# Gathered patch taps of a vision tower: all copies on ScalarE, three operations per half chunk, in place of GpSimd

## The chip, the cores and the metric

The kernel runs on one core of a Trainium2 chip. The metric is the device time of one execution in microseconds (us), as the median of several runs. The engines are named as in the profile: PE is TensorE's matmul side (PEld its weight loads), DVE is VectorE, ACT is ScalarE, POOL is GpSimd, SP is SyncE, which here only issues transfers.

## What is computed

32 images of 64 x 1000 numbers go through one block of a vision tower. In the reference (cut):

```python
p = _unfold(x, 64, 25, 64, 12)                 # 82 patches per image, 25 columns wide, one every 12
h = gelu(einsum('bnk,kd->bnd', p, weight) + bias, approximate=False)
h = concatenate([cls_tok, h], axis=1)          # 83 tokens of 64 channels
h = h + attention1(layernorm(h))               # 8 heads, mixed with a positional softmax
z = layernorm(h); z = z + attention2(rmsnorm(z))   # causal, rotary, 4 query heads on 2 key heads
h = h + z + moe(rmsnorm(z))                    # router, top 2 of 8 experts, hidden 170
```

A patch takes every one of 64 rows and 25 columns. The columns are called taps here: tap o of patch n is column 12 n + o of the image.

## The kernel before

The images are worked in 8 chunks of 4 (`G = 4`). A chunk is loaded in two halves of 2 images. Both halves go through the one buffer `xs`: its lower 64 partitions hold the image, its upper 64 the same shifted by one column, so that a matmul with 128 rows takes two taps at once. The first half of chunk 0 uses `xs` and the second a borrowed buffer.

**The taps.** A copy gathers them from `xs` into `xe` (128 x 7 tap pairs x 4 images x 83 columns): six tap pairs in one operation of 128 x 996 elements that reads with a step of 12 elements, and the last pair in one of 128 x 166. For chunk 0 ACT does it; for chunks 1 to 7 POOL does, in `gather_taps` (L1395 and L1396). Then `patch` (L527) runs 14 matmuls over `xe` into the bank `pM`, in four parts; `embed` on ACT evicts the result to `emb`, `tokens` transposes it and ACT applies the gelu, which gives `res`.

**Waits around it.** A copy waits for the load of its half (`ld_x`) and for the end of the previous chunk's patch matmuls (`patch_ps`), since `xe` has one buffer. `patch` waits for all copies of its chunk (`xe_done`). The load of the next half (`load` on SP) waits for the copy of the half before it, since `xs` has one buffer.

**The rest of a chunk.** The norms' steps are split: moments on DVE, root, centring and scaling on POOL (`ln_y`, `ln_xc`, `ln_yn`), the rounded high part on ACT and the low part on POOL (`ln_ysp`), a transpose on PE and its eviction `xt` on ACT. First attention: `queries` (hi on ACT, qk on DVE), `spread_k1` (kb, two halves of four copies each on ACT), and for each of four images `s1` (scores), the maxima (`nm`) on DVE, their high and low parts (a cast and a subtraction, L1089 and L1091, `mx`), a transpose of these on PE (`mt1`, L619), `qm` on DVE, the transposed scores `st1`, the exponential `ex` on ACT, the product with the values `av1`, evicted as `avt` on ACT. The second attention has the same steps, `s2` to `av2`. The experts are 12 tiles a chunk: `gate` and `up` on PE, tanh (`th`) on ACT, `gb` and `hid` on DVE, `down` on PE.

**What sets the order.** Each engine works through a written list of steps, one list for each engine (`TENSOR_ORDER`, `SCALAR_ORDER`, `VECTOR_ORDER`, `GPSIMD_ORDER`, `SYNC_ORDER`), by the function `pipeline`. A word such as `taps.2.1` is a step with its chunk and its part. Steps of up to four chunks are interleaved, and every engine works strictly in its list's order.

Of the kernel before, what the change touches and what calls it, by code (L numbers as in the profile page):

```python
# [63 lines left out]
patch.0.0 patch.0.1 patch.0.2 patch.0.3 tokens.0 xt1.0 values1.0 queries.0.0 queries.0.1 queries.0.2 queries.0.3  # L64
s1.0.0 position.0 s1.0.1 mt1.0.0 s1.0.2 patch.1.0 st1.0.0 mt1.0.1 patch.1.1 patch.1.2 s1.0.3 patch.1.3 mt1.0.2
st1.0.1 av1.0.0 mt1.0.3 st1.0.2 tokens.1 av1.0.1 st1.0.3 av1.0.2 av1.0.3 patch.2.0 patch.2.1 patch.2.2 patch.2.3
yt1.0 xt1.1 values1.1 queries.1.0 queries.1.1 position.1 queries.1.2 queries.1.3 proj1a.0 proj1b.0 tokens.2 s1.1.0
s1.1.1 xt2.0 mt1.1.0 s1.1.2 p2a.0 st1.1.0 p2b.0 mt1.1.1 xt1.2 mt1.1.2 av1.1.0 st1.1.1 rst.0.0 rst.0.1 st1.1.2
rst.0.2 av1.1.1 s1.1.3 values1.2 av1.1.2 s2.0.0 patch.3.0 s2.0.1 mt2.0.0 st2.0.0 mt2.0.1 s2.0.2 mt1.1.3 patch.3.1
st2.0.1 st1.1.3 av2.0.0 mt2.0.2 patch.3.2 queries.2.0 s2.0.3 queries.2.1 av2.0.1 st2.0.2 queries.2.2 av1.1.3  # L70
queries.2.3 patch.3.3 av2.0.2 yt1.1 mt2.0.3 position.2 s1.2.0 st2.0.3 av2.0.3 s1.2.1 proj1a.1 yt2.0 proj1b.1
proj2a.0 s1.2.2 proj2b.0 tokens.3 mt1.2.0 mt1.2.1 st1.2.0 patch.4.0 patch.4.1 patch.4.2 patch.4.3 mt1.2.2 s1.2.3
av1.2.0 xt2.1 st1.2.1 p2a.1 st1.2.2 av1.2.1 xt3.0 av1.2.2 logits.0 mt1.2.3 gate.0.0 p2b.1 st1.2.3 gate.0.1 av1.2.3
up.0.0 yt1.2 xt1.3 gate.0.2 rst.1.0 up.0.1 rst.1.1 gate.0.3 wtt.0 up.0.2 wb.0.0 rst.1.2 wb.0.1 gate.0.4 wb.0.2
up.0.3 queries.3.0 gate.0.5 s2.1.0 down.0.0 s2.1.1 gate.0.6 proj1a.2 up.0.4 mt2.1.0 queries.3.1 proj1b.2 gate.0.7
wb.0.3 s2.1.2 mt2.1.1 values1.3 up.0.5 st2.1.0 gate.0.8 position.3 s2.1.3 up.0.6 gate.0.9 mt2.1.2 tokens.4 st2.1.1
queries.3.2 up.0.7 down.0.1 queries.3.3 up.0.8 av2.1.0 st2.1.2 gate.0.10 patch.5.0 up.0.9 down.0.2 av2.1.1 patch.5.1
mt2.1.3 up.0.10 gate.0.11 patch.5.2 up.0.11 av2.1.2 st2.1.3 patch.5.3 s1.3.0 av2.1.3 down.0.3 yt2.1 xt2.2 s1.3.1
proj2a.1 mt1.3.0 proj2b.1 st1.3.0 mt1.3.1 s1.3.2 p2a.2 sum.0 p2b.2 av1.3.0 st1.3.1 xt1.4 mt1.3.2 s1.3.3 xt3.1
logits.1 gate.1.0 av1.3.1 st1.3.2 rst.2.0 up.1.0 gate.1.1 av1.3.2 values1.4 rst.2.1 rst.2.2 up.1.1 mt1.3.3 gate.1.2  # L80
s2.2.0 up.1.2 wtt.1 s2.2.1 gate.1.3 mt2.2.0 st1.3.3 s2.2.2 wb.1.0 up.1.3 gate.1.4 queries.4.0 mt2.2.1 st2.2.0 up.1.4
wb.1.1 gate.1.5 st2.2.1 wb.1.2 queries.4.1 av2.2.0 s2.2.3 gate.1.6 up.1.5 down.1.0 queries.4.2 mt2.2.2 gate.1.7
up.1.6 wb.1.3 queries.4.3 av2.2.1 st2.2.2 up.1.7 gate.1.8 mt2.2.3 down.1.1 gate.1.9 st2.2.3 av2.2.2 up.1.8 av1.3.3
gate.1.10 up.1.9 down.1.2 up.1.10 s1.4.0 gate.1.11 up.1.11 yt1.3 av2.2.3 position.4 s1.4.1 yt2.2 down.1.3 proj2a.2
mt1.4.0 proj2b.2 st1.4.0 proj1a.3 mt1.4.1 proj1b.3 st1.4.1 tokens.5 s1.4.2 av1.4.0 sum.1 s1.4.3 xt3.2 av1.4.1
logits.2 gate.2.0 mt1.4.2 up.2.0 gate.2.1 xt2.3 st1.4.2 gate.2.2 p2a.3 up.2.1 av1.4.2 p2b.3 gate.2.3 wtt.2 xt1.5
up.2.2 gate.2.4 mt1.4.3 wb.2.0 up.2.3 wb.2.1 rst.3.0 up.2.4 wb.2.2 gate.2.5 st1.4.3 down.2.0 queries.5.0 up.2.5
gate.2.6 rst.3.1 wb.2.3 queries.5.1 up.2.6 rst.3.2 gate.2.7 queries.5.2 down.2.1 up.2.7 gate.2.8 s2.3.0 queries.5.3
values1.5 av1.4.3 s2.3.1 up.2.8 gate.2.9 patch.6.0 mt2.3.0 down.2.2 s2.3.2 gate.2.10 yt1.4 patch.6.1 mt2.3.1 st2.3.0
up.2.9 patch.6.2 av2.3.0 patch.6.3 up.2.10 s2.3.3 gate.2.11 mt2.3.2 s1.5.0 proj1a.4 st2.3.1 up.2.11 proj1b.4 av2.3.1  # L90
st2.3.2 mt2.3.3 s1.5.1 position.5 st2.3.3 av2.3.2 s1.5.2 av2.3.3 tokens.6 yt2.3 s1.5.3 down.2.3 proj2a.3 mt1.5.0
proj2b.3 st1.5.0 xt2.4 mt1.5.1 p2a.4 sum.2 mt1.5.2 p2b.4 st1.5.1 xt3.3 av1.5.0 logits.3 gate.3.0 mt1.5.3 st1.5.2
av1.5.1 rst.4.0 up.3.0 av1.5.2 st1.5.3 rst.4.1 gate.3.1 rst.4.2 av1.5.3 up.3.1 gate.3.2 yt1.5 up.3.2 s2.4.0 wtt.3
xt1.6 wb.3.0 gate.3.3 queries.6.0 s2.4.1 queries.6.1 proj1a.5 mt2.4.0 wb.3.1 st2.4.0 gate.3.4 mt2.4.1 proj1b.5
s2.4.2 wb.3.2 queries.6.2 up.3.3 av2.4.0 st2.4.1 values1.6 down.3.0 gate.3.5 queries.6.3 up.3.4 mt2.4.2 position.6
gate.3.6 av2.4.1 s2.4.3 up.3.5 wb.3.3 xt2.5 gate.3.7 st2.4.2 p2a.5 up.3.6 mt2.4.3 gate.3.8 down.3.1 up.3.7 st2.4.3
p2b.5 av2.4.2 gate.3.9 s1.6.0 av2.4.3 up.3.8 yt2.4 s1.6.1 down.3.2 gate.3.10 mt1.6.0 proj2a.4 up.3.9 rst.5.0 rst.5.1
st1.6.0 proj2b.4 gate.3.11 rst.5.2 s1.6.2 patch.7.0 up.3.10 patch.7.1 patch.7.2 up.3.11 patch.7.3 s2.5.0 av1.6.0
down.3.3 mt1.6.1 s2.5.1 s1.6.3 xt3.4 mt2.5.0 sum.3 mt1.6.2 logits.4 gate.4.0 mt2.5.1 st2.5.0 up.4.0 st1.6.1 s2.5.2
gate.4.1 tokens.7 st2.5.1 gate.4.2 av2.5.0 av1.6.1 st1.6.2 up.4.1 av2.5.1 s2.5.3 wtt.4 av1.6.2 wb.4.0 gate.4.3  # L100
up.4.2 wb.4.1 mt2.5.2 gate.4.4 mt2.5.3 st2.5.2 up.4.3 wb.4.2 mt1.6.3 st2.5.3 gate.4.5 up.4.4 st1.6.3 xt1.7 up.4.5
gate.4.6 av2.5.2 down.4.0 queries.7.0 av2.5.3 queries.7.1 up.4.6 gate.4.7 yt2.5 values1.7 up.4.7 queries.7.2
gate.4.8 wb.4.3 queries.7.3 proj2a.5 av1.6.3 up.4.8 proj2b.5 gate.4.9 down.4.1 up.4.9 yt1.6 position.7 up.4.10
gate.4.10 s1.7.0 down.4.2 xt3.5 s1.7.1 proj1a.6 gate.4.11 logits.5 up.4.11 gate.5.0 proj1b.6 mt1.7.0 up.5.0 down.4.3
s1.7.2 sum.4 wtt.5 mt1.7.1 gate.5.1 st1.7.0 wb.5.0 up.5.1 gate.5.2 wb.5.1 mt1.7.2 st1.7.1 up.5.2 wb.5.2 gate.5.3
av1.7.0 st1.7.2 up.5.3 gate.5.4 xt2.6 down.5.0 gate.5.5 up.5.4 p2a.6 s1.7.3 av1.7.1 gate.5.6 up.5.5 p2b.6 av1.7.2
wb.5.3 gate.5.7 up.5.6 mt1.7.3 down.5.1 up.5.7 gate.5.8 st1.7.3 up.5.8 rst.6.0 rst.6.1 gate.5.9 rst.6.2 up.5.9
down.5.2 s2.6.0 av1.7.3 gate.5.10 s2.6.1 yt1.7 s2.6.2 mt2.6.0 gate.5.11 up.5.10 st2.6.0 mt2.6.1 st2.6.1 av2.6.0
# [1547 lines left out]
```

## Time and profile before

| | |
|---|---|
| runs | 535.57, 536.63, 536.67 us; median 536.63 |
| the profiled execution | 534.73 us, its span 532.8 us |
| mean granted PE clock | 0.815 |
| busy | PE 80%, PEld 60%, DVE 65%, ACT 48%, POOL 34% |

The span is what the trace covers; the rest of the execution's time lies around it. A granted clock of 1.00 is 2.4 GHz on PE, 0.50 is 1.2 GHz.

### The profile page before, as it was taken

The numbers are of one execution on the slowest core, as the hardware profiler recorded it, in microseconds if no ns is written. First come the engines' busy times: TensorE is split into PE (matmuls) and PEld (weight loads), VectorE is DVE, ScalarE is ACT, GpSimd is POOL, SyncE is SP. The second block draws the span as 40 slices with busy tenths as digits, with TensorE's granted clock in tenths as the row PEclk, the third lists the DMA queues.
The fourth block names the chain that finished last, engine by engine and source line by source line (L and its number), as shares of the span: only waits on it lengthen the run. The fifth ranks groups of instructions, "written<-read, shape, count | busy, mean of one in ns | idle before, by whom it ended". The sixth has DMA issues, their size and how long they took to land. (4 is left out here: it accounts for less than half of the span.)

```text
span 532.8 us, 9773 instructions
## 1 busy us (share of the span) xinstructions
PE 423.9 (80%) x3160; PEld 320.6 (60%) x3160; DVE 346.5 (65%) x1037; ACT 255.4 (48%) x592; POOL 181.2 (34%) x226
## 2 busy tenths in 40 slices
...
PEclk9985757568896998699659979979897995579787
...
GB/s 205 169 54 95 66 112 167 1 78 1 84 74 70 86 1 81 5 1 2 8 1 1 1 83 4 79 1 8 2 0 4 6 1 1 8 1 1 6 1 6
...
## 3 DMA queue, kind: packets, MB, share of 16 engines
...
## 5 line engine op out<-in xcount | busy, mean ns | idle before, releaser
L1017 ACT ACTIVATE th<-pG 114x336 f32<-114x336 f32 x96 | 43.0, 448 | 54.7 <-PE pG L500 53.2
L527 PE MATMUL pM<-xe,wp 128*128 128x332 f32 x112 | 43.5, 530 | 26.4 <-ACT xe L810 24.1
L1285 DVE TENSOR_TENSOR hid<-gb,pU 114x336 f32<-114x336 f32 x96 | 48.0, 500 | 18.7 <-PE pU L500 9.3
L1277 DVE SCALAR_TENSOR_TENSOR gb<-th,pG 114x336 f32<-114x336 f32 x96 | 47.8, 498 | 16.1 <-ACT th L1017 15.7
L500 PE MATMUL pG<-xt,wh 128*114 128x336 f32 x96 | 40.5, 422 | 8.4 <-DVE gb L1277 8.2
L527 PEld LDWEIGHTS pM<-xe,wp 128*128 128x128 f32 x112 | 24.6, 233 | 35.9 <-issue 28.6
L1395 POOL COPY xe<-xs 128x996 f32<-128x996 f32 x14 | 27.2, 1946 | 51.7 <-PE pM L527 30.6
L500 PE MATMUL pU<-xt,wh 128*114 128x336 f32 x96 | 42.6, 444 | 2.3 <-DVE hid L1285 2.0
L1409 POOL TENSOR_TENSOR ln_y<-ln_v,minus_half 83x4 f32<-83x4 f32 (+1 forms) x16 | 22.0, 1373 | 52.6 <-DVE ln_v L1175 34.6
L810 ACT ACTIVATE kb<-qk 32x332 fp32r<-32x332 f32 (+1 forms) x80 | 38.0, 475 | 1.1 <-DVE qk L1070 0.2
L1078 DVE TENSOR_REDUCE nm<-pS 83x8 f32<-83x664 f32 x32 | 27.0, 843 | 17.0 <-PE pS L500 16.6
L500 PE MATMUL pA<-ex,v 128*32 128x84 f32 x768 | 31.3, 274 | 4.5 <-ACT avt L810 2.2
L500 PE MATMUL pG<-xt,wl 128*114 128x336 f32 x96 | 34.5, 359 | 0.0
L500 PE MATMUL pU<-xt,wl 128*114 128x336 f32 x96 | 34.1, 355 | 0.0
L500 PE MATMUL pS<-qm,kb 128*83 128x84 f32 x256 | 31.2, 283 | 3.0 <-ACT ex L919 2.6
L500 PE MATMUL pM<-wh,xt 128*83 128x96 f32 (+3 forms) x128 | 27.0, 265 | 6.2 <-ACT xt L810 4.8
L500 PEld LDWEIGHTS pS<-qm,kb 128*83 128x83 f32 x256 | 28.5, 192 | 5.7 <-issue 4.6
L919 ACT ACTIVATE ex<-pS 83x672 f32<-83x672 f32 x32 | 23.2, 726 | 17.9 <-PE pS L500 17.4
L619 PE MATMUL pA<-cs,mx 83*128 83x83 f32 x128 | 23.0, 266 | 9.1 <-DVE mx L1091 6.7
L500 PEld LDWEIGHTS pM<-wh,xt 128*83 128x83 f32 x128 | 23.7, 188 | 9.9 <-ACT xt L810 6.9
L500 PE MATMUL pS<-kb,qk 128*83 128x336 f32 x64 | 20.2, 403 | 11.1 <-ACT kb L810 8.5
L500 PEld LDWEIGHTS pA<-ex,v 128*32 128x32 f32 x768 | 17.3, 122 | 18.6 <-issue 11.7
...
## 6 DMA issues: line engine op xcount, KB each, us to landing
...
```

The source lines that it names most:

```text
L500: return nc.tensor.matmul(o, l, r, start=start, stop=stop)
L527: last = nc.tensor.matmul(pM[:, 0:G * NB], wp[:, k].rearrange("p a c -> p (a c)"), xe[:, k].rearrange("p b n -> p (b n)"), start=k == 0, s ...
L619: last = nc.tensor.transpose(pA[:, t * TP:t * TP + T], mx[:, b % 2, t].bitcast(F), ident[0:T, 0:T])
L810: return nc.scalar.activation(o, i, ACT.Copy)
L919: nc.scalar.activation(dst, src, ACT.Exp, scale=scale).then_inc(a["ex_done"], 1)
L1017: nc.scalar.activation(th[:, :], pG[0:HT_ROWS, 0:GT], ACT.Tanh, scale=0.5).then_inc(th_done, 1)
L1078: V.tensor_reduce(nm[:, b % 2, :], scores, AX, ALU.max, negate=True).then_inc(a["nm_done"], 1)
L1277: V.scalar_tensor_tensor(gb[:, k % 3, :], th[:, :], 1.0, pG[0:HT_ROWS, 0:GT], ALU.add, ALU.mult).then_inc(gb_done, 1)
L1285: V.tensor_tensor(hid[:, k % 6, :], gb[:, k % 3, :], pU[0:HT_ROWS, 0:GT], ALU.mult).then_inc(hid_done, 1)
L1395: P.tensor_copy(xe[:, 0:HALF, 2 * half:2 * half + 2], taps(xs)).then_inc(xe_done, 1)
L1409: P.tensor_tensor(n["y"][:, :], n["v"][:, :], bc(minus_half[:, :], [T, n["v"].shape[1]]), ALU.pow).then_inc(n["root"], 1)
```

## The change

`gather_taps` leaves POOL, and ACT makes the copies of all chunks. The long copy of six tap pairs is cut into two of three pairs (128 x 498 elements each); with the last pair a half chunk has three operations, which are steps of their own in `SCALAR_ORDER` (`taps.c.half.part`), so that other steps may stand between them. The counts that wait for `xe_done` follow (3 a half chunk, 6 a chunk). All five lists are written anew.

```diff
-        def taps(images):
-            return images[:, :, 0:SW * NB + SW].rearrange("p b (n o) -> p b n o", o=SW)[:, :, 0:NB, 0:2 * HALF:2] \
+        def taps(images, part):
+            return images[:, :, 0:SW * NB + SW].rearrange("p b (n o) -> p b n o", o=SW)[:, :, 0:NB, SW // 2 * part:SW // 2 * part + SW // 2:2] \
                 .rearrange("p b n o -> p o b n")
...
-                    sp.wait_ge(xe_done, 2 * (2 * c + half))
+                    sp.wait_ge(xe_done, 3 * (2 * c + half))
...
-                    pe.wait_ge(xe_done, 4 * c + 4)
+                    pe.wait_ge(xe_done, 6 * c + 6)
...
         def _(act):
-            def gather_taps(c, half):
-                if later(c):
-                    return
-                act.wait_ge(ld_x[half], 32)
-                images = first_half if half else xs
-                copy(xe[:, 0:HALF, 2 * half:2 * half + 2], taps(images)).then_inc(xe_done, 1)
-                copy(xe[:, HALF, 2 * half:2 * half + 2], last_tap(images)).then_inc(xe_done, 1)
+            def gather_taps(c, half, part):
+                if part == 0:
+                    act.wait_ge(ld_x[half], 32 * c + 32)
+                    if later(c):
+                        act.wait_ge(patch_ps, c)
+                images = first_half if half and not later(c) else xs
+                pair = slice(2 * half, 2 * half + 2)
+                if part < 2:
+                    copy(xe[:, 3 * part:3 * part + 3, pair], taps(images, part)).then_inc(xe_done, 1)
+                else:
+                    copy(xe[:, HALF, pair], last_tap(images)).then_inc(xe_done, 1)
...
         def _(pool):
-            def gather_taps(c, half):
-                if c == 0:
-                    return
-                pool.wait_ge(ld_x[half], 32 * c + 32)
-                pool.wait_ge(patch_ps, c)
-                P.tensor_copy(xe[:, 0:HALF, 2 * half:2 * half + 2], taps(xs)).then_inc(xe_done, 1)
-                P.tensor_copy(xe[:, HALF, 2 * half:2 * half + 2], last_tap(xs)).then_inc(xe_done, 1)
...
 GPSIMD_ORDER
-ln1.0 ln1_out.0 taps.1.0 taps.1.1 taps.2.0 position.0 ln1.1 taps.2.1 ln1_out.1 taps.3.0 position.1 ln2.0 ln2_out.0
+ln1.0 position.0 ln1_out.0 ln1.1 ln1_out.1 position.1 ln2.0 ln2_out.0 ln1.2 ln1_out.2 rope.0 rope_low.0 position.2
```

What the new lists move is shown at three places. First ACT in chunk 0, from the eviction of the first norm's transpose (`xt`) to the first exponential (`ex`). `xe` are the taps, `v` and `pv` evictions of the values and of the positional product. Before:

```order
L810 ACTIVATE ln_ysp<-ln_yn 83x4x64
L810 ACTIVATE xt<-pM 128x4x83
L875 ACTIVATE hi<-pS 128x336 x2
L875 ACTIVATE hi<-pS,cs 128x336
L810 ACTIVATE v<-pM 83x32x8
L875 ACTIVATE hi<-pS,cs 128x336
L810 ACTIVATE kb<-qk 32x4x83 x8
L810 ACTIVATE pv<-pM 83x256
```

And of the change:

```order
L814 ACTIVATE xe<-xs 128x3x166 x2
L814 ACTIVATE xe<-xs 128x166
L814 ACTIVATE xt<-pM 128x4x83
L883 ACTIVATE hi<-pS 128x336 x2
L814 ACTIVATE v<-pM 83x32x8
L814 ACTIVATE pv<-pM 83x256
L883 ACTIVATE hi<-pS,cs 128x336
L814 ACTIVATE kb<-qk 32x4x83 x4
L883 ACTIVATE hi<-pS,cs 128x336
L814 ACTIVATE xe<-xs 128x3x166 x2
L814 ACTIVATE xe<-xs 128x166
L814 ACTIVATE kb<-qk 32x4x83 x4
```

Both halves of chunk 1's taps now stand here, one ahead of `xt`, one between the two halves of `kb`; `pv` has moved ahead of the third and fourth `hi`.

Second, ACT where chunk 3's patches are embedded (`emb`), between the two halves of chunk 2's `kb`. Before:

```order
L810 ACTIVATE kb<-qk 32x4x83 x4
L810 ACTIVATE avt<-pA 128x84
L810 ACTIVATE emb<-pM 64x4x82
L828 ACTIVATE emb<-pM,ch 64x4x82
L810 ACTIVATE kb<-qk 32x4x83 x4
L919 ACTIVATE ex<-pT 83x336
L810 ACTIVATE pv<-pM 83x256
```

And of the change:

```order
L814 ACTIVATE kb<-qk 32x4x83 x4
L814 ACTIVATE xe<-xs 128x3x166 x2
L814 ACTIVATE xe<-xs 128x166
L814 ACTIVATE emb<-pM 64x4x82
L836 ACTIVATE emb<-pM,ch 64x4x82
L927 ACTIVATE ex<-pT 83x336
L814 ACTIVATE avt<-pA 128x84
L814 ACTIVATE kb<-qk 32x4x83 x4
```

The taps of chunk 4's first half stand ahead of the embedding, and an exponential ahead of the second half of `kb`.

Third, POOL where chunk 7's second half was gathered, between the second norm's low part and the rotary sum (`rp`). Before:

```order
L1430 TENSOR_TENSOR zz<-ln_xc,ln_y 83x256
L1402 TENSOR_TENSOR ln_ysp<-ln_yn,ln_ysp 83x4x64
L1395 COPY xe<-xs 128x6x166
L1396 COPY xe<-xs 128x166
L1460 TENSOR_TENSOR rp<-rp 83x384
```

And of the change:

```order
L1429 TENSOR_TENSOR zz<-ln_xc,ln_y 83x256
L1401 TENSOR_TENSOR ln_ysp<-ln_yn,ln_ysp 83x4x64
L1459 TENSOR_TENSOR rp<-rp 83x384
L1497 TENSOR_TENSOR ysum<-yw 128x336
L1466 TENSOR_TENSOR rs<-rp,rph 83x4x4x16
```

The two copies are gone from POOL; on ACT that chunk's taps stand one by one between other steps.

## Rows read from the trace of the kernel before

**Rows 1.** The page: busy time of each engine, and the PE clock in 40 slices.
```profile
PE 423.9 (80%) x3160; PEld 320.6 (60%) x3160; DVE 346.5 (65%) x1037; ACT 255.4 (48%) x592; POOL 181.2 (34%) x226
...
PEclk9985757568896998699659979979897995579787
```

**Rows 2.** Busy us by stretch: PE, PEld, DVE, ACT, POOL, granted clock, DMA share, GB/s.
```profile
0.00:100.00 100.00, 48.19 (x282) 36.35 (x282) 42.79 (x109) 37.77 (x68) 45.93 (x50) 0.74 0.52 116
100.00:400.00 300.00, 272.56 (x2210) 210.93 (x2209) 222.82 (x678) 174.05 (x414) 107.63 (x138) 0.85 0.14 30
400.00:532.80 132.80, 103.14 (x672) 73.36 (x671) 80.84 (x252) 43.62 (x112) 27.67 (x40) 0.78 0.02 4
```

**Rows 3.** Instructions on tile xe: duration ns min/median/max, first and last start.
```profile
L1395 POOL COPY xe<-xs x14: 1905/1942/1987, 38.6 to 345.8; 128x996 f32<-128x996 f32 x14
L1396 POOL COPY xe<-xs x14: 459/469/1830, 40.5 to 347.7; 128x166 f32<-128x166 f32 x14
L810 ACT ACTIVATE xe<-xs x2: 478/1201/1924, 19.4 to 21.2; 128x996 f32<-128x996 f32 x1, 128x166 f32<-128x166 f32 x1
```

**Rows 4.** Timeline of DVE: start us, length us, instruction, idle before it.
```profile
54.20 0.17 DVE L1089 CAST mx<-nm 83x8 fp32r<-83x8 f32 x1
...
62.76 1.62 DVE L1089 CAST mx<-nm 83x8 fp32r<-83x8 f32 x1
...
84.09 1.64 DVE L1151 TENSOR_TENSOR den<-den,pos_s 83x32 f32<-83x32 f32 x1
...
131.65 1.56 DVE L1089 CAST mx<-nm 83x4 fp32r<-83x4 f32 x1
...
165.80 1.83 DVE L1138 TENSOR_TENSOR den<-den,pos_s 83x32 f32<-83x32 f32 x1
...
201.00 1.03 DVE L1089 CAST mx<-nm 83x8 fp32r<-83x8 f32 x1
...
345.62 2.56 DVE L1089 CAST mx<-nm 83x8 fp32r<-83x8 f32 x1
```

**Rows 5.** Timeline of POOL beside the last of them.
```profile
345.82 1.92 POOL L1395 COPY xe<-xs 128x996 f32<-128x996 f32 x1
```

**Rows 6.** Timeline of PE: matmuls that it stood idle before, and for whom.
```profile
64.85 0.36 PE L619 MATMUL pA<-cs,mx 83*128 83x83 f32 x2 [0.91 <-DVE mx L1091]
...
76.15 5.86 PE L527 MATMUL pM<-xe,wp 128*128 128x332 f32 x14 [2.33 <-POOL xe L1396]
...
133.67 0.36 PE L619 MATMUL pA<-cs,mx 83*128 83x83 f32 x2 [0.72 <-DVE mx L1091]
...
202.49 0.54 PE L619 MATMUL pA<-cs,mx 83*128 83x83 f32 x2 [1.32 <-DVE mx L1091]
...
348.44 0.36 PE L619 MATMUL pA<-cs,mx 83*128 83x83 f32 x2 [1.80 <-DVE mx L1091]
```

**Rows 7.** Timeline up to 100 us: POOL's wait for a load, first scores of chunks 0, 1.
```profile
48.48 1.93 POOL L1395 COPY xe<-xs 128x996 f32<-128x996 f32 x1 [7.55 <-DMA xs<-in_x]
...
49.47 0.85 PE L500 MATMUL pS<-kb,qk 128*83 128x336 f32 x2 [4.62 <-ACT kb L810]
...
96.53 0.85 PE L500 MATMUL pS<-kb,qk 128*83 128x336 f32 x2 [3.44 <-ACT kb L810]
```

**Rows 8.** Timeline of PE and ACT around the end of chunk 3's patches.
```profile
130.40 0.72 PE L527 MATMUL pM<-xe,wp 128*128 128x332 f32 x2
...
134.13 1.93 ACT L810 ACTIVATE kb<-qk 32x332 fp32r<-32x332 f32 x4
...
136.12 0.54 PE L500 MATMUL pS<-kb,qk 128*83 128x336 f32 x2 [0.40 <-ACT kb L810]
```

**Rows 9.** Three stretches at the lower clock, columns as in rows 2.
```profile
202.40:205.90 3.50, 3.41 (x23) 3.37 (x23) 1.80 (x5) 0.27 (x1) 2.20 (x4) 0.51 0.61 141
349.20:356.10 6.90, 6.90 (x34) 5.94 (x33) 4.21 (x11) 3.80 (x9) 2.83 (x4) 0.51 0.01 2
438.00:472.10 34.10, 26.39 (x143) 20.32 (x142) 16.54 (x64) 9.53 (x26) 11.20 (x16) 0.50 0.01 3
```

More of the change, by code:

```diff
@@ L63 @@
 TENSOR_ORDER = """
[L64 to L108, printed above, removed]
@@ L114 @@
-gate.6.11 proj2b.7 up.6.11 down.6.3 sum.6 xt3.7 logits.7 gate.7.0 gate.7.1 up.7.0 gate.7.2 up.7.1 up.7.2 gate.7.3
-wtt.7 up.7.3 gate.7.4 wb.7.0 up.7.4 wb.7.1 gate.7.5 up.7.5 wb.7.2 gate.7.6 down.7.0 up.7.6 gate.7.7 wb.7.3 up.7.7
-gate.7.8 down.7.1 up.7.8 gate.7.9 up.7.9 gate.7.10 down.7.2 up.7.10 gate.7.11 up.7.11 down.7.3 sum.7
+patch.0.0 patch.0.1 patch.0.2 patch.0.3 tokens.0 xt1.0 queries.0.0 values1.0 queries.0.1 queries.0.2 position.0
+queries.0.3 s1.0.0 patch.1.0 s1.0.1 patch.1.1 s1.0.2 mt1.0.0 patch.1.2 st1.0.0 patch.1.3 mt1.0.1 mt1.0.2 av1.0.0
```

251 lines of the change are left out of this document (150 added, 101 removed).

## The prediction

> **What bounds the kernel now.** I read the busy line and the clock digits of the page first [rows 1]: TensorE (PE) is busy 80% of the span, VectorE (DVE) 65%, ScalarE (ACT) 48%, GpSimd (POOL) 34%. So PE is what everything is packed around, and time is lost in only two ways: PE stands idle, or PE works at the lower of its two clocks. The table by stretches says where [rows 2]. Up to 100 us PE is idle for 51.8 us (24 of them before the first patch matmul). From 100 to 400 us, 272.6 of 300 us are busy, so only 27.4 us of idle time are left to win or to spoil. The tail from 400 us has 29.7 us idle, at a mean granted clock of 0.78. All gathered taps of chunks 1 to 7 are copied before 348 us, so whatever the change does, it does before that; the tail can change only by its slightly different order and by its clock.
>
> The removed work comes next [rows 3]: POOL does 14 pairs of copies, 1.94 and 0.47 us each, some 34 us in all. ACT has done the same pair for chunk 0: 1.92 and 0.48 us. So on its own the copy is no faster on ACT.
>
> What the copies do to others shows on DVE [rows 4]. The cast of 8 elements that begins each maximum's split takes 0.17 us when nothing disturbs it. The same cast takes 1.62, 1.56, 1.03 and 2.56 us at 62.8, 131.7, 201.0 and 345.6 us, and small SBUF products take 1.64 and 1.83 us instead of 0.19. Each of the six lies beside a long POOL copy; the last, for one, spans the copy of 345.82 to 347.74 and ends 0.44 us after it, when the short copy is running [rows 4, 5]. DVE and POOL hold each other up, one whole instruction at a time. Four times the wait reaches PE: it stands idle 0.91, 0.72, 1.32 and 1.80 us until the second half of that very split is there, and once, at 76.15 us, 2.33 us for the POOL copy itself [rows 6].
>
> **Skill.** The Trainium skill, "SBUF — State Buffer", section "Who interferes with whom", says that DVE and GpSimd share a pair of ports as an exclusive lock held for the whole instruction, while ScalarE never waits on anyone. The trace agrees for the six rows above. By that rule all of the DVE waits caused by the copies vanish, which is the first rival below, priced there from rows.
>
> **The change, part by part.**
> *Length of the copies on ACT.* Two points, 996 elements in 1.924 us and 166 in 0.478 us [rows 3], give 1.74 ns an element and 0.19 us fixed, so half of the long copy (498) takes 1.06 us. A half chunk is 1.06 + 1.06 + 0.48 = 2.6 us, about 2.4 from start to start. For 14 half chunks ACT gets 34 to 36 us: its busy time goes from 255 to about 291 us, and POOL's from 181 to about 146. For chunk 0 the split costs about 0.1 us a half, 0.2 us in the path to the first patch matmul.
>
> *DVE released, 100 to 348 us.* The gaps of 1.32 and 1.80 us go: −3.1 us. The PE clock fell to 0.5 just after each [rows 9]; 3.5 and 6.9 us were spent there. Matmul pairs of 336 columns need 0.56 us at 1.2 GHz and 0.31 at 2.4, but much other work is not bound by the stream; I take 40% as what the low clock costs, 4 us, and count half, since the clock may fall at another place: −2.0 us. Smaller releases (1.83 us at 165.8 and the like) meet a DVE that is 74% busy here, and shorten it by some 5 us of which little is waited for: −1.0 us.
>
> *Up to 100 us.* POOL is replaced by ACT in places that PE waits on. I follow ACT's new order with the lengths of the trace. The copy for chunk 1, half 0, stands in front of the eviction of xt and delays it 0.9 us. The second half stands between the two halves of the kb copies (1.93 us each), and the pv eviction stands before the third hi. The first scores, before at 49.47 [rows 7], come at about 54.7: 0.9 + 2.4 + some 1.9 for the serial steps. But PE has then done the position matmuls (2.2 us) and interleaves the patch matmuls earlier, so patch 1 ends about 2.1 us later than before, at 64.2. Behind it is a chain that both kernels have: copy 2.0 waits for patch 1, load 2.1 for that copy, and a load takes 7.5 us to land [rows 7]. Patch 2 starts at 64.3 + 2.4 + 7.6 + 2.4 = 76.7 instead of 76.15: +0.6, and the 2.33 us of idle stay. Then the released DVE gives 1.8 us at 84 us [rows 4], copy 3.0 ahead of the pv eviction takes 1.0 back, and the gelu of chunk 2 (with its table load 2.1 us) now stands behind the second kb half, not before it. I get the scores of chunk 1 at about 95.6 where they were at 96.53 [rows 7]: −0.9 us.
>
> *Chunk 4's first half, 131 to 139 us.* Its three operations stand ahead of the embedding's eviction and of the second kb half (1.93 us), and they too wait for the end of patch 3, at 131.1, which comes before the first kb half is through (133.0). The second kb half ended at 136.06 and the scores began at 136.12; now 2.4 us of copies, and an exp and an eviction (some 0.6 us), stand ahead of it as well, and the scores come at about 139.0 [rows 8]. PE has then done a transposed score and a value product (1.3 us) which it did afterwards before. Net +1.6 us, with the 0.72 us gap already inside.
>
> *Chunks 5 to 7, 150 to 348 us.* Six half chunks, 15.6 us of ACT, cut in pieces of at most 1.06 us between evictions and tanhs. ACT is 58% busy between 100 and 400 us [rows 2], PE 91%. Bounds: nothing if each piece lies in ACT's idle time; 15.6 us if each holds PE up in full. The nearest row is that of chunk 4, where 2.4 us cost 1.6, but that is one block, ahead of a wait; here most are single pieces. I take +2.0 us, a third of a microsecond a half chunk.
>
> Sum: +0.2 − 0.9 + 1.6 − 3.1 − 2.0 − 1.0 + 2.0 = −3.2 us, rounded to −3.5 for POOL's own steps (norms, rope), which no longer queue behind a copy of 2.4 us. The profiled execution took 534.73 us (span 532.8, 1.9 around it) and gives 531.2; the median of the runs, 536.63, lies 1.9 above it, and I forecast 533.0.
>
> **The rivals.** (1) *No lock is left and DVE matters more than I count.* The six rows alone hold 9 us of DVE time above the undisturbed lengths, and DVE is the second busiest engine where PE is packed. If the search has turned them into earlier releases throughout, the gain is 3.5 us and 5 to 9 more: 524 to 528. For it: four of six reached PE. Against: the other two didn't visibly. Chance 0.20.
> (2) *ACT in front of PE, slower.* Place: the six half chunks from 150 us on, and chunk 4's second half. ACT works in order, and a tap copy that waits for a load or for the patch matmuls holds the tanh and exp behind it. If each of the seven costs what chunk 4's first half costs (1.6 us), that is 11.2 us instead of 2.0, 9.2 more: about 542. It decides from 0.8 us a half chunk on, where the sum is zero. For it: the measured 96 tanhs are waited for by DVE and PE. Against: pieces of 1 us and 42% of ACT idle. Chance 0.22.
> (3) *The clock.* PE spends 34.1 us at 0.5 from 438 us on [rows 9] in nearly the same order in both kernels. A further such stretch of 20 us elsewhere costs 20 × 0.4 = 8 us (541 us), one saved gives as much (525). Chance 0.08 for the costly side; the other I count in rival 1.
> (4) *No change to be measured.* Gains and exposures cancel to within 0.2%, 535.6 to 537.7 us. 0.2% is about what a measurement of this kernel can tell from no change. Chance 0.12.
> My own forecast, 530 to 535.5 us, has 0.38.
>
> **How the numbers follow.** Faster: 0.38 + 0.20 = 0.58. Same 0.12. Slower: 0.22 + 0.08 = 0.30. The range reaches down to the larger release (524) and up to where rival 2 costs most of its price (541), leaving about 0.1 on each side: 524 to 541. The likeliest case alone would be 530 to 535.5.
>
> **What would show it.** In the profile after: ACT tap copies of about 1.06 us for 128x498; no cast of the maxima beyond some 0.5 us, except beside other POOL work; no PE gaps before the mt transposes like the four above; POOL near 146 us and ACT near 291 us busy; scores of chunk 0 near 54 to 55 us, patch 2 near 76.7, and scores of chunk 2 near 139 us with PE idle ahead of them. The forecast is wrong if PE's idle time from 100 to 400 us grows above 27 us because of waits on ACT, if the casts stay long, or if the time at the low clock changes by more than 10 us.

## The result, and the profile after

| | before | after |
|---|---|---|
| runs side by side on one chip | 531.92 to 536.67 us, 4 runs; median 536.10 | 513.45 to 518.93 us, 4 runs; median **513.87** |
| ratio, with its 95% interval | | **0.9671** (0.9573 to 0.9769) |
| the profiled execution | 534.73 us, span 532.8 | 514.21 us, span 512.1 |

The kernel is 3.3% faster. The forecast was 533.0 us, and its range of 524 to 541 does not hold the result. A ratio here leaves out executions more than 1.5% above the fastest of their kernel; a median is over all of them.

The page after the change answers to [rows 1]: busy time by engine, and the granted PE clock in 40 slices.

```profile
span 512.1 us, 9789 instructions
PE 402.5 (79%) x3160; PEld 300.7 (59%) x3160; DVE 330.7 (65%) x1037; ACT 284.7 (56%) x636; POOL 145.8 (28%) x198
...
PEclk9985757558799999999789999999699996589697
```

PE was idle for 532.8 − 423.9 = 108.9 us before and is idle for 512.1 − 402.5 = 109.6 us now. **All 21 us come out of PE's busy time**, with the same 3160 matmuls: PE does the same work at a higher granted clock. At a mean clock of c the share of time at the lower level is 2 (1 − c): 0.37 of 532.8 us before, 197 us, and 0.272 of 512.1 us after, 139 us. 58 us less of it gave 21.4 us, 0.37 us for each. This does not hang on the two profiled executions: over all executions with a clock on record the kernel before had 0.790 to 0.835, the changed kernel 0.845 to 0.864.

The windows show where. They are cut at the same work, not at the same time: the first tanh of the experts of chunk 0 is at 157.3 us in both traces, the first of chunk 4 at 366.0 us before and at 347.1 after. Columns as in [rows 2]; first the kernel before, then after.

```profile
0.00:157.30 157.30, 96.49 (x686) 73.40 (x687) 75.59 (x201) 67.26 (x134) 67.47 (x73) 0.76 0.43 94
...
157.30:366.00 208.70, 193.90 (x1536) 151.07 (x1536) 161.79 (x498) 120.26 (x292) 77.64 (x101) 0.85 0.13 27
366.00:532.80 166.80, 133.49 (x942) 96.17 (x939) 109.07 (x339) 67.93 (x168) 36.12 (x52) 0.82 0.02 4
```

```profile
0.00:157.30 157.30, 97.66 (x687) 73.91 (x688) 66.99 (x199) 86.50 (x160) 45.85 (x56) 0.75 0.43 94
...
157.30:347.10 189.80, 173.66 (x1539) 133.56 (x1538) 156.71 (x503) 131.59 (x311) 63.31 (x89) 0.97 0.15 30
347.10:512.10 165.00, 131.19 (x938) 93.18 (x936) 106.96 (x337) 66.59 (x166) 36.66 (x53) 0.85 0.02 4
```

Nothing is won up to 157.3 us. In the middle the same work takes 18.9 us less: PE busy −20.2, PE idle +1.3 (14.8 to 16.1), the clock up from 0.85 to 0.97. The tail gives 1.8 us, again PE busy time.

The instructions on tile xe after the change answer to [rows 3] (duration ns min/median/max, first and last start).

```profile
L814 ACT ACTIVATE xe<-xs x45: 474/1064/1110, 19.4 to 334.7; 128x498 f32<-128x498 f32 x30, 128x166 f32<-128x166 f32 x15
L814 ACT ACTIVATE xe<-v x3: 473/1058/1066, 21.7 to 23.6; 128x498 f32<-128x498 f32 x2, 128x166 f32<-128x166 f32 x1
```

Of PE's timeline after the change, the waits that answer to [rows 6 to 8]; in brackets the idle time before the matmul, and for whom.

```profile
54.41 0.57 PE L504 MATMUL pS<-kb,qk 128*83 128x336 f32 x1 [7.44 <-ACT kb L814]
...
76.75 0.92 PE L531 MATMUL pM<-xe,wp 128*128 128x332 f32 x1 [1.47 <-ACT xe L814]
...
97.14 0.57 PE L504 MATMUL pS<-kb,qk 128*83 128x336 f32 x1 [1.70 <-ACT kb L814]
...
134.10 0.46 PE L504 MATMUL pM<-v,pos_t 128*83 128x32 f32 x2 [1.77 <-ACT emb L836]
...
201.94 0.33 PE L564 MATMUL pM<-cs,ln_ysp 83*128 83x83 f32 x2 [0.98 <-DVE rp L1191]
```

The clock beside two places of [rows 9]: the stretch after 202 us that was at 0.51 is at full clock, and the long one in the tail has shrunk from 34.1 to 23.9 us.

```profile
202.00:205.40 3.40, 3.01 (x50) 2.59 (x54) 1.56 (x5) 2.66 (x9) 2.12 (x4) 1.00 0.00 0
...
427.50:451.40 23.90, 18.71 (x98) 16.21 (x97) 12.24 (x43) 8.24 (x22) 7.04 (x11) 0.50 0.02 5
```

On DVE, no cast of the maxima takes more than 0.66 us now ([rows 4]: up to 2.56).

### The profile page after: what moved, and what is told of

Same layout as the page of the kernel before. It is cut to its first block and busy times, and to the rows that moved or that the text cites. A ratio compares the mean times of both kernels' runs of the same rounds, so it can differ in the third digit from the quotient of the medians.

```text
span 512.1 us, 9789 instructions
## 1 busy us (share of the span) xinstructions
PE 402.5 (79%) x3160; PEld 300.7 (59%) x3160; DVE 330.7 (65%) x1037; ACT 284.7 (56%) x636; POOL 145.8 (28%) x198
## 5 line engine op out<-in xcount | busy, mean ns | idle before, releaser
L504 PE MATMUL pU<-xt,wh 128*114 128x336 f32 x96 | 39.7, 413 | 2.8 <-DVE hid L1293 2.5
L814 ACT ACTIVATE xe<-xs 128x498 f32<-128x498 f32 (+1 forms) x45 | 37.8, 881 | 0.1
L504 PE MATMUL pA<-ex,v 128*32 128x84 f32 x768 | 29.1, 258 | 5.3 <-ACT avt L814 2.9
L504 PE MATMUL pU<-xt,wl 128*114 128x336 f32 x96 | 32.5, 339 | 0.0
L504 PE MATMUL pG<-xt,wl 128*114 128x336 f32 x96 | 32.5, 338 | 0.0
L927 ACT ACTIVATE ex<-pS 83x672 f32<-83x672 f32 x32 | 23.2, 725 | 16.1 <-PE pS L504 15.8
L1078 DVE SCALAR_TENSOR_TENSOR qk<-hi,cs,pS 128x336 fp32r<-128x336 f32 x32 | 17.6, 560 | 19.6 <-ACT hi L883 19.5
L504 PE MATMUL pS<-qm,kb 128*83 128x84 f32 x256 | 28.4, 269 | 2.2 <-DVE nm L1086 1.5
L504 PEld LDWEIGHTS pS<-qm,kb 128*83 128x83 f32 x256 | 26.3, 179 | 5.0 <-issue 2.3
L1450 POOL TENSOR_TENSOR resb<-res,sm 83x256 f32<-83x256 f32 x8 | 5.8, 728 | 79.9 <-DVE h L1174 79.9
L814 ACT ACTIVATE avt<-pA 128x168 f32<-128x168 f32 (+1 forms) x64 | 17.3, 270 | 19.2 <-PE pA L504 18.7
## 6 DMA issues: line engine op xcount, KB each, us to landing
v<-in_x SPq DMA_DIRECT2D x1, 500.0 KB, 10.5
```

The costliest lines, as they stand in the source:

```text
L504: return nc.tensor.matmul(o, l, r, start=start, stop=stop)
L814: return nc.scalar.activation(o, i, ACT.Copy)
L927: nc.scalar.activation(dst, src, ACT.Exp, scale=scale).then_inc(a["ex_done"], 1)
L1078: V.scalar_tensor_tensor(qk1[:, t], hi[:, t % 2].bitcast(F), cs[:, HMASK + t // 2:HMASK + t // 2 + 1], pS[:, t % 2, 0:GT], ALU.mult, ALU.a ...
```

## The experiments

The theory: GpSimd's copies hold DVE up; PE then stands once for 1 to 2.5 us, and after that works at 1.2 GHz for 3 to 30 us, which costs more than the gap. The rivals: the new order alone does it; ACT's copies are better for their cut; the span follows the pauses themselves and the clock is an accident. Twelve kernels ran in three groups, each group on one chip beside the kernel before.

| kernel | median us (runs) | ratio, interval | span | PE busy | PE idle | clock |
|---|---|---|---|---|---|---|
| before | 537.67, 536.65, 537.36 by group | 1 | 532.8 | 423.9 | 108.9 | 0.815 |
| after, again | 518.28 (6) | 0.9685 (0.9607 to 0.9764) | 511.2 | 402.0 | 109.2 | 0.864 |
| new order, POOL copies | 537.47 (4) | | 531.3 | 417.7 | 113.6 | 0.827 |
| old order, ACT copies | 531.04 (10) | 0.9946 (0.9901 to 0.9990) | 529.0 | 409.2 | 119.8 | 0.843 |
| before, tiny copies | 521.56 (4) | | 511.2 | 405.7 | 105.5 | 0.854 |
| after + unused POOL copies | 530.62 (10) | 0.9891 (0.9845 to 0.9937) | 531.0 | 415.9 | 115.1 | 0.837 |
| after + unused POOL fills | 520.21 (4) | 0.9702 (0.9633 to 0.9771) | 515.9 | 403.5 | 112.4 | 0.862 |
| after, tiny copies | 503.68 (4) | 0.9374 (0.9320 to 0.9428) | 502.5 | 400.1 | 102.4 | 0.872 |
| after, long copy uncut | 522.69 (4) | 0.9749 (0.9689 to 0.9809) | 521.1 | 413.0 | 108.1 | 0.834 |
| after + pauses at 158, 201 us | 534.04 (4) | 0.9925 (0.9843 to 1.0006) | 527.8 | 416.1 | 111.7 | 0.836 |
| after + pause at 198 us | 532.71 (4) | | 531.4 | 421.4 | 110.0 | 0.822 |
| after + pauses at 104 us | 525.69 (10) | 0.9706 (0.9657 to 0.9755) | 529.1 | 418.1 | 111.0 | 0.826 |
| chunk 1's copies on POOL | 512.68 (6) | 0.9581 (0.9525 to 0.9636) | 514.1 | 407.5 | 106.6 | 0.855 |

Span, PE busy and clock are those of the profiled execution; idle is span less busy. Three kernels have no ratio on record; for them only medians and single executions can be compared.

**The changed kernel once more.**

> The changed kernel once more, unaltered, beside the three others on one chip, as the base that they are measured from. Both theories: a ratio to the kernel before of 0.957 to 0.977, that is 509 to 524 us. If its time at the low granted clock again lies near 142 us (199 before) and its idle TensorE time near 110 us, the gain is one of the clock; if another execution shows a long low stretch after 200 us and still takes 514 us, that reading falls.

As expected: 0.9685, clock 0.864, idle 109.2. Its six executions have spans of 511.2 to 522.0 us at clocks of 0.864 to 0.845. The same instructions differ by 11 us between executions, and the clock goes with it. By 2 (1 − c) that is 139 and 162 us at the lower level: 0.47 us for each.

### Which part of the change: the order, the engine, the cut

**New order, copies on POOL.** All lists of the new kernel; the two operations per half chunk are POOL's at their old places among its norms.

```diff
             def gather_taps(c, half):
-                if part == 0:
-                    act.wait_ge(ld_x[half], 32 * c + 32)
...
+                P.tensor_copy(xe[:, 0:HALF, 2 * half:2 * half + 2], taps(xs)).then_inc(xe_done, 1)
+                P.tensor_copy(xe[:, HALF, 2 * half:2 * half + 2], last_tap(xs)).then_inc(xe_done, 1)
```

> The new lists on all engines, but the copies of chunks 1 to 7 back on GpSimd, two operations a half chunk, each behind the step it stood behind in the old list. Theory A (the engine: the copies hold VectorE by the shared ports, PE is starved in single longer gaps, and the clock falls after them): most of the gain is lost, 528 to 536 us, time at the low clock back near 190 us. Rival B (the newly searched orders carry the gain, whichever engine copies): stays near 514 to 520 us, low clock near 145 us. Rival C (chance: any reshuffling moves the clock episodes): anything between, with no relation to the long casts.

537.47 us, beside 537.67 for the kernel before: the order alone gives nothing that can be told (530.02 to 541.72 us in four executions, beside 531.14 to 546.51). Its timeline shows a hold again: the held product, POOL's copy beside it, and PE behind both. From 207 to 232 us its mean clock is 0.52.

```profile
203.30 0.16 DVE L1087 CAST mx<-nm 83x8 fp32r<-83x8 f32 x1
203.50 3.13 DVE L1089 TENSOR_TENSOR mx<-nm,mx 83x8 fp32r<-83x8 f32 x1
...
204.70 1.90 POOL L1393 COPY xe<-xs 128x996 f32<-128x996 f32 x1
...
206.69 0.36 PE L617 MATMUL pA<-cs,mx 83*128 83x83 f32 x2 [2.38 <-DVE mx L1089]
```

**Old order, copies on ACT.** The lists of before for PE, DVE, POOL and the rest of ACT (SP has the new list); ACT's copies in three pieces, each behind the step that it follows in the new list.

```diff
-spread_k1.0.0 spread_k1.0.1 position.0 st1.0.0 av1.0.0 st1.0.1 embed.1 tokens.1
+spread_k1.0.0 spread_k1.0.1 position.0 st1.0.0 taps.2.0.0 taps.2.0.1 taps.2.0.2 av1.0.0 st1.0.1 embed.1 tokens.1
```

> The old lists of PE, VectorE and GpSimd, and of ScalarE but for the copies, which are made by ScalarE in three operations, each behind the step that it stands behind in the new list (SyncE's list is the new one). Theory A (the engine): most of the gain is there, 515 to 522 us, low clock near 150 us. Rival B (the orders): 532 to 540 us, because the order was not searched for ScalarE's added 35 us. Rival C (chance): anything between.

531.04 us, a ratio of 0.9946, far from the 515 to 522 us of theory A. The engine alone gives 3 us by the ratio, 6 to 7 by the medians. Against before, PE busy falls by 14.7 us (the clock, 0.815 to 0.843), but 10.9 us of it come back as idle time, as in this wait for ACT:

```profile
139.42 0.33 PE L619 MATMUL pA<-cs,mx 83*128 83x83 f32 x2 [2.70 <-ACT avt L810]
```

So the parts don't add: about 0 for the order, 3 to 7 for the engine, 17 to 22 for both. The new lists remove idle time that ACT's copies expose in the old ones (119.8 against 109.6 us).

**The long copy uncut.**

```diff
-                if part < 2:
-                    copy(xe[:, 3 * part:3 * part + 3, pair], taps(images, part)).then_inc(xe_done, 1)
-                else:
+                if part == 0:
+                    copy(xe[:, 0:HALF, pair], taps(images)).then_inc(xe_done, 2)
+                elif part == 2:
```

> The changed kernel with the long copy whole again (128x996 in 1.92 us) at the place of its first part, so two operations a half chunk. If cutting it matters, because tanh and exp waiting behind 1.9 us instead of 1.06 leave PE idle and let the clock fall, 518 to 528 us; if not, 512 to 517 us.

522.69 us. PE idles *less* than in the changed kernel (108.1 against 109.6) and the span is 9 us longer, since PE is busy 10.5 us more. After 204.7 us the clock stands low for 17.1 us, where the changed kernel keeps it; the same window of both, uncut first:

```profile
204.70:221.80 17.10, 15.67 (x107) 14.07 (x108) 9.81 (x38) 7.68 (x20) 1.59 (x4) 0.50 0.00 1
```

```profile
204.70:221.80 17.10, 14.89 (x146) 11.68 (x144) 14.42 (x51) 11.69 (x32) 1.48 (x4) 1.00 0.01 2
```

107 matmuls in one, 146 in the other. Yet the gap ahead is the same: PE stands 0.98 us at 202.43 in the uncut kernel and 0.98 us at 201.94 in the changed one, which keeps its clock. So the length of the last gap doesn't decide it alone. The ratios, 0.9749 and 0.9685, have intervals that overlap, so a gain of the cut is likely but not shown.

### What a copy costs at all

**Before, with tiny copies.** Both copies of chunks 1 to 7 move one column; the rest of the gather is left out.

```diff
-                P.tensor_copy(xe[:, 0:HALF, 2 * half:2 * half + 2], taps(xs)).then_inc(xe_done, 1)
+                P.tensor_copy(xe[:, 0, 2 * half:2 * half + 1, 0:1], xs[:, 0:1, 0:1]).then_inc(xe_done, 1)
```

> The kernel before in all its orders, but each of GpSimd's copies for chunks 1 to 7 is cut to a single column of 128 elements, so that the later chunks compute on chunk 0's patches (part of the computation is left out). It takes the copies' length and their hold on VectorE away without giving ScalarE anything. Theory A (the hold and what the clock makes of it): 512 to 522 us, the four long casts at 0.2 us, low clock near 150 us. Rival B (orders): only the five gaps of 7 us go, 527 to 531 us, low clock near 190 us.

521.56 us: POOL's copies cost 16 us in the old order, by the medians. Between the profiled executions it is 21.6 us, 3.4 of PE idle time and 18.2 of PE busy time. That split rests on one execution: the profiled one, at a clock of 0.854, was the fastest of four, and the three others were at 0.824 to 0.827, with spans near 520 us. By 2 (1 − c) these had 180 to 183 us at the lower level, 14 to 17 less than before; at 0.37 us for each that is some 6 of their 13 us, so the clock may be only half of it there.

**After, with tiny copies.** ACT's copies of chunks 1 to 7 move one column, the rest of the gather is left out.

```diff
-                if part < 2:
+                if later(c):
+                    copy(xe[:, 3 * part, 2 * half:2 * half + 1, 0:1], xs[:, 0:1, 0:1]).then_inc(xe_done, 1)
+                elif part < 2:
```

> The changed kernel, but ScalarE's copies for chunks 1 to 7 are cut to one column of 64 to 128 elements (later chunks compute on chunk 0's patches; part of the computation is left out). It prices ScalarE's 34 us of copies in the new orders. Theory A (they are hidden from 150 us on, exposed a little up to then by the load chain): 506 to 513 us. Rival (they are on PE's path throughout): 495 to 503 us.

503.68 us, against 513.87 and 518.28 for the changed kernel, between the two ranges that were expected. ACT's copies still cost 10 us or more (16 by the ratios), and in the profiled executions all of it is early: the patches of chunk 2 start at 71.75 us, not at 76.75, the first tanh of chunk 0 comes at 147.7 us, not at 157.3, and PE idles 7 us less over the span.

```profile
71.75 1.47 PE L531 MATMUL pM<-xe,wp 128*128 128x332 f32 x2
```

From that tanh on both take 354.8 us, so the copies of the later chunks are hidden. With tiny copies, then the changed kernel:

```profile
147.70:502.50 354.80, 305.55 (x2484) 226.82 (x2482) 264.97 (x840) 188.17 (x476) 101.05 (x143) 0.91 0.08 18
```

```profile
157.30:512.10 354.80, 304.85 (x2475) 226.74 (x2473) 263.67 (x839) 198.18 (x477) 99.97 (x142) 0.91 0.09 18
```

### Who holds whom

**Unused copies on POOL, in the changed kernel.** For chunks 5 to 7, at the places in POOL's list where the kernel before has its copies, POOL copies constants into a dead buffer. They wait for no load, and nothing waits for them.

```diff
+            def idle_copies(c, half):
+                if c < 5:
+                    return
...
+                P.tensor_copy(ws[:, 0:12 * NB].rearrange("p (o n) -> p o n", o=12), by_column)
+                P.tensor_copy(ws[:, 12 * NB:14 * NB].rearrange("p (o n) -> p o n", o=2), by_column[:, 0:2, :])
```

> The changed kernel plus copies on GpSimd that nobody uses, as long as the old ones (128x996 and 128x166, step of 12 elements), for chunks 5 to 7 at the places in GpSimd's list where the old copies stood; they read the constants and write a buffer that is no longer used. Theory A: VectorE's casts beside them grow to 1 to 2.5 us again, PE gets gaps of 1 to 2 us between 160 and 350 us, clock episodes come back there, 518 to 530 us. Rival B: the new orders bear them, 514 to 517 us.

530.62 us, 12 to 17 us above the changed kernel (11 by the ratios): most of the gain is gone, though POOL has nothing to deliver. Three small DVE operations and the copies beside them, then PE and its clock:

```profile
157.44 3.29 DVE L1245 TENSOR_TENSOR rt<-rt,rsm 83x32 f32<-83x32 f32 x1
...
158.73 1.94 POOL L1404 COPY ws<-cs 128x996 f32<-128x996 f32 x1
...
166.70 1.95 POOL L1404 COPY ws<-cs 128x996 f32<-128x996 f32 x1
...
166.87 2.24 DVE L1147 TENSOR_TENSOR den<-den,pos_s 83x32 f32<-83x32 f32 x1
...
201.86 3.13 DVE L1100 TENSOR_TENSOR mx<-nm,mx 83x8 fp32r<-83x8 f32 x1
...
205.05 0.54 PE L624 MATMUL pA<-cs,mx 83*128 83x83 f32 x2 [2.38 <-DVE mx L1100]
```

Two windows there, columns as in [rows 2]:

```profile
200.00:204.00 4.00, 2.28 (x24) 1.91 (x22) 3.73 (x6) 1.34 (x3) 2.18 (x3) 1.00 0.00 0
204.00:231.20 27.20, 24.46 (x172) 22.09 (x173) 15.78 (x49) 12.14 (x28) 7.00 (x11) 0.50 0.00 1
```

At 203.5 us PE stands still, at 204 its clock falls to 1.2 GHz and stays there for 27.2 us.

**The same with fills.** The two copies are replaced by two fills (1.43 and 0.58 us), which write SBUF and read none of it.

```diff
+                P.memset(ws[:, 0:1600], 0.0)
+                P.memset(ws[:, 1600:NSPLIT], 0.0)
```

> As the run with unused GpSimd copies, but with two fills of 1600 and 576 numbers in the place of each pair, about 2 us, which write the unused buffer and read nothing. GpSimd is as busy and as late. If the copies did harm through VectorE's hold (a product of two SBUF operands is held by a GpSimd operation that reads), the two long products (3.3 and 3.1 us) are short again and the time is 514 to 520 us, with only a cast held here and there. If it was GpSimd's own lateness, it is 526 to 532 us as with the copies.

520.21 us, a ratio of 0.9702 beside 0.9685 for the changed kernel and 0.9891 with the copies: fills of POOL, 2 us each pair, cost nothing that can be told. So it is not POOL's lateness. The trace says which operations they hold: the same product that a copy held for 2.24 us passes in 0.19 beside a fill, but a cast and a tensor_scalar are held.

```profile
166.13 1.44 POOL L1403 MEMSET ws<- 128x1600 f32 x1
...
166.31 0.19 DVE L1147 TENSOR_TENSOR den<-den,pos_s 83x32 f32<-83x32 f32 x1
...
199.48 2.12 DVE L1224 TENSOR_SCALAR rms_v<-rms_a 83x4 f32<-83x4 f32 x1
199.62 1.44 POOL L1403 MEMSET ws<- 128x1600 f32 x1
...
335.05 2.25 DVE L1098 CAST mx<-nm 83x8 fp32r<-83x8 f32 x1
335.31 1.44 POOL L1403 MEMSET ws<- 128x1600 f32 x1
```

The Trainium skill, "SBUF — State Buffer", section "Who interferes with whom", states just this split: a DVE instruction with two SBUF inputs contends with a GpSimd instruction that reads SBUF and not with one that only writes, while cast and tensor_scalar have modes that take the shared ports, in which they contend with GpSimd. The rows agree.

### What a gap costs, and where

**Two pauses of DVE**, no POOL work. One is right behind `probabilities.0`, one right behind `mx1.3.1`, where the copies above had held DVE; each is two reductions over 1036 numbers into a spare tile.

```diff
+            def pause(n):
+                for i in range(2):
+                    V.tensor_reduce(spare[:, 2 * n + i:2 * n + i + 1], cs[:, 0:CEND].rearrange("p (a n) -> p a n", a=1), AX, ALU.max)
```

> The changed kernel, with VectorE held up twice by work of its own that nobody uses, two maxima over 1036 numbers of the constants (about 2.4 us together), once where the unused GpSimd copy of the earlier run held a product of the router for 3.3 us (near 158 us), once where it held the low part of a maximum for 3.1 us (near 197 us). GpSimd does nothing new. If two such holds are what cost those 16 us, by their own length (some 5 us) and by the clock episodes that follow, 524 to 531 us. If GpSimd's lateness or its six copies together did it, the pauses cost at most their own length: 515 to 519 us.

534.04 us, above the 524 to 531 that the theory expected: 4.7 us of DVE work in two places give most of the gain back (0.9925). PE idle grows by 2.1 us, PE busy by 13.6. PE's two gaps, and a window with the clock behind the second:

```profile
161.83 0.41 PE L504 MATMUL pG<-xt,wh 128*114 128x336 f32 x1 [2.16 <-DVE gb L1285]
...
204.21 0.34 PE L504 MATMUL pM<-wh,xt 128*83 128x96 f32 x1 [1.75 <-ACT v2n L814]
```

```profile
204.10:228.00 23.90, 22.01 (x155) 19.51 (x155) 13.41 (x44) 12.36 (x29) 4.86 (x9) 0.50 0.00 1
```

**One pause**, the one at 198 us (`pause.0` behind `mx1.3.1`).

```diff
-mx1.3.1 rms.1 p2a.2 mt1.3.1
+mx1.3.1 pause.0 rms.1 p2a.2 mt1.3.1
```

> The changed kernel with one pause of VectorE, two reductions over 1036 numbers (2 x 1.216 us by the run with two pauses), put right behind the maximum of chunk 1's third tile, at about 198 us. Clock theory: TensorE stands once for 2 to 2.5 us near 201 us, the granted clock falls behind it for 17 to 27 us, and the price is the 2.4 us or less of the pause and about 0.37 us for each us at the low clock: 6 to 12 us, so 520 to 526 us. Rival (the span follows the length of the pause alone, on the path): at most 2.5 us, 514 to 516.5 us, and no further stretch at the low clock. A third outcome would be that one gap does not do it and both are needed: the clock stays up, and the time is as in the rival.

532.71 us against 518.28 on the same chip, above both theories: 14 us by the medians for 2.35 us of DVE. Its fastest execution took 522.69 us and that of the changed kernel 513.35, so 9 us is the safer figure; it is within what the clock theory expected and more than the rival's 2.5. Up to 196 us the trace runs 0.5 us behind the changed kernel. Then the pause and the gap that it makes on PE, and two windows with the clock:

```profile
198.26 2.35 DVE L1305 TENSOR_REDUCE spare<-cs 128x1 f32<-128x1036 f32 x2
...
202.06 0.25 PE L504 MATMUL pM<-wh,xt 128*83 128x96 f32 x1 [1.75 <-ACT v2n L814]
```

```profile
199.30:202.70 3.40, 1.65 (x22) 1.53 (x20) 3.33 (x8) 1.06 (x2) 1.40 (x2) 1.00 0.00 0
202.70:226.60 23.90, 21.70 (x151) 19.13 (x150) 13.34 (x46) 11.93 (x29) 4.19 (x8) 0.50 0.00 1
```

In the changed kernel the second window holds 197 matmuls at 1.00; here it holds 151 at 0.50. Behind it come further low stretches that the changed kernel lacks, and the mean clock is 0.822 for 0.864. PE idle hardly differs (110.0 and 109.6). These rows are of one of the three longer executions; the fastest had a clock of 0.849 and a span of 520.6 us.

**Two pauses where the clock is low already**, behind `mx1.1.1` and `mx1.1.2`, at 104 and 106 us.

```diff
-mx1.1.1 mx1.1.2 p2b.0
+mx1.1.1 pause.0 mx1.1.2 pause.1 p2b.0
```

> The changed kernel with two pauses of 2.4 us each, of the same instructions as in the run with pauses at 158 and 201 us, but put behind the maxima of chunk 1's first two tiles, near 100 to 106 us, where the granted clock is at its lower level already (89.6 to 120.3 us in the changed kernel). Clock theory: there is no clock to lose, so the two cost at most their own 4.9 us and possibly less, 514 to 520 us, against the 20 us (534.0) that the same instructions cost at 158 and 201 us. Rival (a pause of VectorE delays all that follows by more than its length wherever it stands, through the order of the queues): 525 to 535 us here too.

Ratio 0.9706 (0.9657 to 0.9755), against 0.9685 for the changed kernel in the same group: 1 us for 4.7 us of pauses, where the same instructions at 158 and 201 us cost 2.4%. PE's gap is larger than those behind the pauses at 158 and 201 us; below it a window of later, with the clock:

```profile
109.33 0.51 PE L623 MATMUL pA<-cs,mx 83*128 83x83 f32 x2 [4.15 <-DVE qm L1120]
```

```profile
297.00:317.50 20.50, 20.18 (x168) 18.17 (x167) 10.56 (x44) 11.81 (x27) 8.51 (x13) 0.50 0.03 6
```

The median over all ten, 525.69, is above what the theory expected, though, and 7 us above the changed kernel's: the price here is 1 to 7 us. Spans go from 515.6 us at a clock of 0.870 to 532.8 at 0.822. The profiled one, 529.1 at 0.826, is 2.9 us late at 157 us and has a low stretch at 297 us with no gap over 0.5 us in the 40 us ahead of it. So a gap is not the only thing that brings the clock down, and what else does stays open.

**Chunk 1's copies back on POOL**, behind `ln1_out.0`, where DVE is idle; ACT keeps the rest.

```diff
-ln1.0 position.0 ln1_out.0 ln1.1 ln1_out.1
+ln1.0 position.0 ln1_out.0 taps.0 taps.1 ln1.1 ln1_out.1
```

> The changed kernel, but the copies of chunk 1 alone are GpSimd's again, in two operations per half, right behind the first layer norm of chunk 0; ScalarE has those of all other chunks. By the trace of the changed kernel ScalarE's six copies of chunk 1 (about 5 us) stand ahead of kb, for which the first scores waited until 54.41 us; GpSimd is free there and VectorE does nothing that a copy could hold. Queue theory: first scores near 50 us, patch 1 some 4 us earlier, patch 2 at 72.5 to 73 instead of 76.75, and with the clock after 150 us as in the changed kernel a total of 508 to 514 us. Clock theory: the stretches at the low clock before 120 us shift with the gaps, and the 4 us are kept only if no new one opens after 150 us; where one does (10 to 27 us long) the total is 514 to 525 us.

512.68 us, with the lowest ratio of the full kernels, 0.9581, against 0.9685 beside it; the intervals overlap by a hair. The six executions took 510.34 to 515.84 us, those of the changed kernel 513.35 to 524.10. It probably beats the changed kernel too, which is not shown. But not for my reason: the first scores come 0.8 us earlier, not 4, since they wait for the second half of kb, and that now waits for DVE's qk.

```profile
53.64 0.85 PE L504 MATMUL pS<-kb,qk 128*83 128x336 f32 x2 [5.89 <-ACT kb L814]
```

PE idle is 3.0 us less (106.6), while the profiled execution had a lower clock than the changed kernel's (0.855) and a longer span (514.1).

## Why the prediction was wrong, step by step

**The sign and the hold were right.** The long casts are gone, and the runs with unused copies and with fills show that POOL's copies make such holds. The first rival came nearer, with 524 to 528 us, but expected earlier releases of DVE; the gain came as PE busy time, and PE's idle time did not fall.

**The terms of length were near.** A copy of 128x498 takes 1.064 us (1.06 forecast), POOL is busy 145.8 us (146). ACT is busy 284.7 us (291), 29 us more than before and not 36.

**Up to 157 us the sum was near.** First scores at 54.41 us (54 to 55), patch 2 at 76.75 (76.7), though PE waited there 1.47 us and not 2.33. The scores of chunk 1 came at 97.14, not 95.6, so the −0.9 was +0.6. The first scores of chunk 2 came at 136.89, 0.8 us later than before, not at 139: the first half of kb was through at 130.5, not at 133.0, and the second ran from 134.31 on. PE did stand 1.77 us, ahead of 134.10. At 157.3 us both kernels stand at the same tanh: 0, where +0.2 − 0.9 + 1.6 gave +0.9.

**The idle terms of the middle were 3 us off.** −3.1 for the two gaps, −1.0 for the smaller releases and +2.0 for ACT in chunks 5 to 7 give −2.1; PE's idle time in that work rose by 1.3 us. The two gaps did go, but others of about 1 us came, as at 201.94.

**The step that failed is the clock term.** I counted the two low stretches right behind the two gaps (3.5 and 6.9 us), took 40% of them and halved it: −2.0 us. The stretch after 157.3 us gave −20.2 us of PE busy time, the whole span −21.4. The 40% was good: 21.4 us for 58 us at the lower level is 0.37. What was wrong was the time: I priced 10.4 us of low clock where 58 changed, −2.0 us where PE's busy time fell by 21.4. At a mean of 0.85, the 208.7 us before held some 63 us at the lower level, and after the change 11. I had the figure 0.85 in [rows 2], and read only the two stretches that touched a held cast. The third rival treated the rest as chance, 0.08 for the costly side, and I had made a change of more than 10 us at the low clock a sign against my forecast; that is the sign that came.

**Which low stretches went.** Four of the six in that part of the profile before lie at neither priced gap, 51 of its 61 us (columns as in [rows 2]); below them, the matmul that PE stood idle for ahead of the first.

```profile
164.90:175.10 10.20, 9.83 (x32) 6.78 (x33) 7.33 (x18) 5.37 (x13) 3.49 (x6) 0.50 0.46 100
212.70:222.90 10.20, 10.12 (x67) 8.89 (x67) 7.38 (x28) 5.03 (x12) 0.45 (x2) 0.50 0.03 8
257.00:277.40 20.40, 18.94 (x97) 15.46 (x98) 11.84 (x37) 9.64 (x24) 7.91 (x12) 0.50 0.01 3
311.70:321.90 10.20, 10.20 (x92) 8.72 (x92) 6.91 (x26) 5.81 (x17) 5.01 (x9) 0.50 0.53 110
```

```profile
163.36 0.41 PE L500 MATMUL pG<-xt,wh 128*114 128x336 f32 x1 [1.55 <-DVE gb L1277]
```

No POOL copy runs in the 10 us ahead of any of them. The gap of 1.55 us stands behind a DVE that POOL's rotary sums hold, and the kernel with tiny copies has it too (1.56 us, then 6.8 us at the lower level); it has the one near 257 us as well (1.02 us, then 13.6 us), but not the second and the fourth stretch. So it keeps 20 us of the 61, the changed kernel 10. That the copies' leaving takes most of this time away is shown in these profiles; by which path it does so for stretches with no copy near is not.

**What the pauses show in its place.** A pause of DVE of 2.35 us at 198 us costs 9 to 14 us, with a PE gap of 1.75 us and 23.9 us at half clock behind it. At 104 us, in a stretch that is low anyhow, twice as much costs about 1 us by the ratio and 7 by the medians. The price of a hold is then likely mostly that of the clock it loses.

**Rival 2, ACT in front of PE**, is true in the old order (idle +10.9 us) and nearly gone in the new one (+0.7). **Open** is why the clock fell in some places with no gap of note, and stayed up after gaps of 1.0 us at others (201.94 and 213.36 in the changed kernel); the clock of one execution can't be forecast from its gaps as I have them.
